# Attention and a mixture of experts: GpSimd's four scatters of a tile put behind both rotations, ScalarE's copies of the rows put at the end of its beat

## The diff under test

GpSimd waits for the slots and issues all four scatters of a tile after both rotations, where before two of them came at the beginning of its beat. ScalarE makes all four copies of the rows at the end of its beat, where before they stood around the copy of k. VectorE's wait for the scatters of the tile two before moves up to the first write into `rows`.

```diff
--- before.py
+++ after.py
@@ -436,14 +436,6 @@
                                          rows[:, q, k, :], None).then_inc(scattered[q], 16)
 
             def step(i, p, half, on):
-                if "E" in on:
-
-                    pool.wait_ge(rowvals_ready, i - 4)
-                    alone(pool)
-                    pool.wait_ge(slot_ready, i - 4)
-                    alone(pool)
-                    if "B" in on:
-                        dispatch(1 - p, range(2))
                 if "M" in on:
 
                     reached(pool, xh2_ready, i - 3)
@@ -459,7 +451,12 @@
                     reached(pool, qT_done, i)
                     rotate(i, q_sb, q_cos, q_sin, q_rot, qparts_ready, q_ready)
                 if "E" in on:
-                    dispatch(1 - p, range(2 if "B" in on else 0, TOPK))
+
+                    pool.wait_ge(rowvals_ready, i - 4)
+                    alone(pool)
+                    pool.wait_ge(slot_ready, i - 4)
+                    alone(pool)
+                    dispatch(1 - p, range(TOPK))
                 if isinstance(i, int) and i == 4:
 
                     pool.wait_ge(blank_rows, 16 * 8)
@@ -516,21 +513,10 @@
                     act.dma_start(ctxT[:, q, :], ctxT_d[:, bass.ds((i + 1) * P, P)]).then_inc(ctx_in[q], 16)
                 if "V" in on:
                     exp_group(i - 2, 3)
-                if "R" in on:
-
-                    if not isinstance(i, int) or i >= 6:
-                        act.wait_ge(scattered[p], 16 * TOPK * (half + -2))
-                    act.wait_ge(xh2_ready, i - 3)
-                    for k in range(2):
-                        a.copy(rows[:, p, k, 0:DIM], xh2[:, p, :])
                 if "A" in on:
                     act.wait_ge(kv_done, i + 1)
                     reached(act, kparts_ready, i)
                     a.copy(k_sb[:], ps_kv[:, 0:256]).then_inc(k_in, 1)
-                if "R" in on:
-                    for k in range(2, TOPK):
-                        m = a.copy(rows[:, p, k, 0:DIM], xh2[:, p, :])
-                    m.then_inc(rowvals_ready, 1)
                 if "M" in on:
 
                     act.wait_ge(shift_ready, i + 2)
@@ -586,6 +572,14 @@
                     a.copy(qT[:, p].rearrange("p c t -> p (c t)"), ps_q[:, 0:256]).then_inc(qT_ready, 1)
                 if "B" in on:
                     exp_group(i - 1, 2)
+                if "R" in on:
+
+                    if not isinstance(i, int) or i >= 6:
+                        act.wait_ge(scattered[p], 16 * TOPK * (half + -2))
+                    act.wait_ge(xh2_ready, i - 3)
+                    for k in range(TOPK):
+                        m = a.copy(rows[:, p, k, 0:DIM], xh2[:, p, :])
+                    m.then_inc(rowvals_ready, 1)
                 if "L" in on:
                     turned_x(i + 1)
 
@@ -833,7 +827,8 @@
                     ch.sync()
                     ch.after(v.scalar_tensor_tensor(jump[:], first_new[:, 0:EXPERTS], float(HALF), block_end[:], ALU.mult, ALU.subtract))
                     ch.after(v.tensor_tensor(slot_e[:], place[:], block_end[:], ALU.add))
-                    dve.wait_ge(rowvals_ready, i - 3)
+                    if not isinstance(i, int) or i >= 6:
+                        dve.wait_ge(scattered[p], 16 * TOPK * (half + -2))
                     v.tensor_tensor(rows[:, p, :, COL_W], top8[:, 0:TOPK], rwsum[:, 0:1].to_broadcast([P, TOPK]), ALU.mult)
                     ch.sync()
                     ch.after(v.scalar_tensor_tensor(spill[:], place[:], 0.0, jump[:], ALU.is_ge, ALU.mult))
@@ -851,8 +846,6 @@
                     ch.sync()
                     link(v.tensor_reduce(slot_k[:], slot_ke[:], AX.X, ALU.add))
 
-                    if not isinstance(i, int) or i >= 6:
-                        dve.wait_ge(scattered[p], 16 * TOPK * (half + -2))
                     v.tensor_copy(slot_i[:, p, :], slot_k[:]).then_inc(slot_ready, 1)
                 return ch.n
 
```

## The program it belongs to

```python
x = x + xattn(layernorm(x), ctx, pos, pos, Wq, Wkv, Wout, bout)
h = layernorm(x)
top_v, top_i = top_k(softmax(h @ gate_weight.T), 4)
top_v = top_v / clip(top_v.sum(-1), 1e-12)
out = x + sum over the chosen experts e of  top_v * ((silu(h @ gate_e.T) * (h @ up_e.T)) @ down_e.T)
```

## The kernel as it stood

| what | us |
|---|---|
| median of three runs | 524.24 |
| the profiled execution's own time | 520.8 |
| its span | 518.6 |
| busy PE / DVE / ACT / POOL over the span | 381.3 / 313.4 / 260.3 / 239.5 |
| 157 to 185 us, two beats: busy PE / DVE / ACT / POOL of 28 | 24.23 / 24.12 / 17.67 / 17.85 |
| a beat, from one `rstd` (159.49) to the next (173.71) | 14.2 |
| one scatter's issue on GpSimd (mean of 64) | 0.98 |
| two copies of the rows on ScalarE (L525) | 0.70 |

### One profiled run, no edit

One profiled execution on the slowest core, in us unless ns is written; L12 is line 12 of the kernel. 1 busy time (PEld: TensorE's weight loads), 2 busy tenths in 40 slices (PEclk: granted clock), 3 DMA queues, 4 the chain that ended last, 5 costly groups with the idle time before them and its releaser, 6 DMA issues.

```text
span 518.6 us, 14215 instructions
## 1 busy us (share of the span) xinstructions
PE 381.3 (74%) x3904; PEld 278.7 (54%) x3904; DVE 313.4 (60%) x1102; ACT 260.3 (50%) x775; POOL 239.5 (46%) x318
## 2 busy tenths in 40 slices
PE   3799887888888998989412987788888888787300
PEld 2477655666666766657311655556666556555100
DVE  3366879878788879886661544444444444444087
ACT  4466646566566656653312555555556555555200
POOL 3433364566656655661452244444444444444400
PEclk9799999999899989985555899999999999999755
DMA  8999544234444111110124787667767666655299
GB/s 210 344 336 334 182 159 142 82 150 157 152 167 167 37 36 46 42 42 22 44 82 135 228 241 208 211 204 216 207 206 213 198 194 188 160 155 155 60 413 359
DMA packets 68141, 89.26 MB, mean 172 GB/s; under 512 B 10741, under 2 KB 60680, under 8 KB 67088
## 3 DMA queue, kind: packets, MB, share of 16 engines
q1 hardware_dynamic: 54944, 64.69, 41.1%
q0 software_dynamic: 7680, 16.93, 9.1%
q10 hardware_dynamic: 5488, 7.28, 3.9%
HBM read 57.07 MB, written 35.98 MB: 179 GB/s over the span
## 4 chain that ended last, share of the span: by engine, by line
PE 36%; DVE 17%; issue 16%; another core or an unknown queue 10%; ACT 9%; POOL 5%; DMA 3%; ACTq 3%; SPq 1%; POOLq 0%; DVEq 0%
PE bank L924 25%; PE bank L928 4%; PE bank L956 4%; ACT shared L613 3%; POOL rows_d L435 3%; PE bank L1077 3%; DVE hid L878 2%; ACT silu L620 2%; DVE shared L722 2%; DVE gu_sb L900 2%; POOL rstd L420 2%; ACTq L283 1%; DVE gu_sb L908 1%; DVE gu_sb L904 1%
## 5 line engine op out<-in xcount | busy, mean ns | idle before, releaser
L924 PE MATMUL bank<-shared 128*64 128x18 f32 (+2 forms) x2304 | 151.9, 297 | 3.5 <-issue 0.8
L477 POOL DMA_INDIRECT res_d<-shared x96 | 94.2, 981 | 117.6 <-ACT shared L627 101.7
L924 PEld LDWEIGHTS bank<-shared 128*64 128x64 f32 (+1 forms) x2304 | 112.1, 139 | 32.1 <-issue 19.5
L435 POOL DMA_INDIRECT rows_d<-rows,slot_i x64 | 62.9, 983 | 69.1 <-DVE slot_i L856 54.2
L878 DVE SCALAR_TENSOR_TENSOR hid<-bank,shared,silu 128x96 f32<-128x96 f32 x96 | 30.5, 318 | 84.6 <-ACT silu L620 63.9
L928 PE MATMUL bank<-const,shared 128*128 128x128 f32 x288 | 53.0, 295 | 27.0 <-DMA shared<-rows_d 16.2
L613 ACT COPY shared<-gu_sb 128x384 f32 x96 | 48.5, 507 | 31.2 <-DMA ids<-rows_d 16.1
L716 DVE TENSOR_REDUCE mx<-bank 128x8 f32<-128x512 f32 x64 | 43.9, 686 | 32.3 <-PE bank L924 32.3
L928 PEld LDWEIGHTS bank<-const,shared 128*128 128x128 f32 x288 | 31.6, 145 | 48.3 <-issue 42.2
L866 DVE COPY shared<-bank 128x256 f32<-128x256 f32 x96 | 36.6, 420 | 33.4 <-issue 17.5
L620 ACT ACTIVATE silu<-bank 128x96 f32<-128x96 f32 x96 | 23.7, 247 | 64.8 <-remote 56.9
(11 more groups left out here) (118 smaller groups left out, 596.4 us busy)
## 6 DMA issues: line engine op xcount, KB each, us to landing
shared<-in_w SPq DMA_DIRECT2D x192, 96.0 KB
rows_d<-blank SPq DMA_DIRECT2D x8, 1560.0 KB, 12.2
shared<-rows_d SPq DMA_DIRECT2D x48, 260.0 KB
gu_sb<-in_gu SPq DMA_DIRECT2D x8, 1536.0 KB
gu_sb<-res_d SPq DMA_DIRECT2D x8, 512.0 KB, 11.8
gu_sb<-res_d ACTq DMA_DIRECT2D x8, 512.0 KB, 12.3
out<-gu_sb ACTq DMA_DIRECT2D x8, 256.0 KB, 8.7
x_all<-in_x SPq DMA_DIRECT2D x1, 1792.0 KB, 9.6
```

What stands on the lines that cost most here:

```text
L435: g.indirect_dma_start(rows_d, bass.IndirectOffsetOnAxis(ap=slot_i[:, q, k:k + 1], axis=0), rows[:, q, k, :], None).then_inc(scattered[q], 16)
L477: g.indirect_dma_start(res_d, bass.IndirectOffsetOnAxis(ap=xb[:, u // 2, u % 2, COL_DEST:COL_DEST + 1].bitcast(I32), axis=0), yb[:, u % NB ...
L924: return t.matmul(out, lhsT, rhs, start=start, stop=stop)
```

## Expected

The prediction took a beat of about 14 us shared by VectorE and TensorE to bound the kernel where the change acts. 524.2 - 3.4 = 520.8 us, with nothing counted for ScalarE's copies or the second half; range 515 to 526.5 us.

## Measured

Run time went up by 11.3%.

The changed kernel is slower: 583.14 us (median of ten runs, 578.93 to 590.65) against 523.73 us (519.22 to 525.83), a ratio of 1.113 with a 95% interval of 1.109 to 1.118. The profiled execution has a span of 577.6 us, 59.0 us more than before. All of it lies in the attention: the block numbers with which the second half begins are fetched at 338.17 us, before at 278.38 us, 59.8 us later.

A forecast was written before the change was run, and what follows sets the result against it.

The forecast's parts named there:

- GpSimd and ScalarE matter only where one of those two waits for them.: Attention beat of about 14 us: VectorE and TensorE share it; the other engines count only where one of these waits.
- Nothing on the path becomes shorter: Steady beat: second scatter ends at 173.60 us, variance for rstd is written at 173.62 us, so moving scatters gains nothing.
- 3.4 us gained from VectorE's waits for `rstd`: Five beats at the attention's start and end: VectorE waits 4.48 us behind scatters, of which 3.4 us would be saved.
- just fit: End of ScalarE's beat: four copies, 1.4 us in all, fill its 1.46 us idle before copying turned x; nothing counted.
- The strongest way to the other side: Copies overrun ScalarE's gap, delaying next x and last exponential 0.4 us in some 14 beats: about 530 us.
- A chance of 0.07 for slower: Whole kernel: the chance of 0.07 given to the changed kernel being slower by over 1%.

## Review

### Why the prediction was wrong

The kernel was forecast at 520.8 us, within 515 to 526.5 us, and took 583.14 us. The main cause: GpSimd's four indirect DMAs, sent one behind the other after the rotations, lie over the moment at which TensorE has turned the attention for the output projection, and its report of that reaches ScalarE only after the last of them. The report was up to 3.8 us late, against 1.5 us at most with two scatters and 0.03 us with none. TensorE then stands still for up to 3.6 us in a beat, its granted clock falls from 2.4 to 1.2 GHz, and ten beats take 199.7 us instead of 147.3. The Trainium skill's page "TensorE: Matmul & The Clock Gate" (Part 1, The HAM clock gate) says that the clock has just these two states and that idleness takes it to the lower one; the trace agrees, with stretches of 1.00, then 0.50 behind the idle time.

- **"GpSimd and ScalarE matter only where one of those two waits for them."** This is the step that failed. It took the waits of the semaphores for the whole of what one engine does to another. GpSimd's scatters act on TensorE's reports although no semaphore joins them. With the move of the scatters alone the kernel took 582.95 us, and with every scatter of the changed kernel replaced by a multiplication at the same place the report was never later than 0.04 us and the last tile's slots, VectorE's last work in the attention, were written at 272.58 us, 58.1 us earlier than in the changed kernel.
- **"Nothing on the path becomes shorter" in a steady beat.** The prediction saw that taking the two scatters from in front of `rstd` gains nothing there, since the variance is ready no earlier. This was right as far as it went, but it asked only what the scatters leave behind and not what they come to lie over. The trace of the kernel before had the answer: ScalarE's copy of the turned attention began 0.03 us after the transposes in a beat without scatters and 1.22 us after in a beat with two, right behind the second one. Its idle time is put down to TensorE there, and was read as TensorE's work, although that had ended 1.22 us earlier.
- **3.4 us gained from VectorE's waits for `rstd`.** This was the whole forecast gain, most of five waits behind the scatters. The waits went away, all of the 4.48 us, but no run shows the gain: without indirect DMAs and with the early `rstd` ten beats took 146.65 us, against 147.28 us in the kernel before, and the last tile's slots came 1.5 us later than there (272.58 and 271.11 us). TensorE's clock was lower in that run (0.93 against 0.98 from 85 to 230 us), so what the waits are worth at the same clock stays open.
- **ScalarE's four copies "just fit" into its idle 1.46 us.** This was right. They took 1.32 to 1.34 us, and with their move alone the kernel took 524.05 us, a ratio of 0.9997 (0.993 to 1.007).
- **The strongest way to the other side** was seen in the copies overrunning their gap, which would give about 530 us. The direction was right, the cause wrong, and so the size too. A chance of 0.07 for slower priced only a delay of some tenths in each beat. A TensorE that stands still pays twice, once for the wait and once for the clock: with idle matmuls put into the wait the clock stayed at 2.4 GHz and ten beats took 173.2 us, so about half or more of the 52.4 us that the change added to them is the clock's.

What stays open is which part of an indirect DMA holds the reports back, GpSimd's writing of it or the transfers that follow. No run parted the two. The trace shows only that the reports don't wait for the transfers to end: three of them came at 162.04 to 162.15 us, and the last scatter's first recorded signal that data has landed at 162.465 us. Open too is what takes the clock down where no report is late, as in three stretches of 6.8 us in the kernel without indirect DMAs.

### What to carry to other kernels

Before indirect DMAs are gathered into one run, look at what TensorE finishes meanwhile: in this kernel two scatters in that place cost little that the runs could show, and four in a row cost 11%. The sign in a trace is an engine that starts well after the end of the matmul that it is said to have waited for, in the beats with scatters and not in those without. Where TensorE's idle time grows by microseconds in a beat, price the clock as well as the wait.

### What the runs showed of the hardware

- A matmul's report can be late while its work is done. The trace's record of semaphore updates in the changed kernel has the reports of three groups of transposes, whose rows begin at 157.86, 158.11 and 158.33 us, at 162.044, 162.086 and 162.145 us, 0.04 and 0.06 us apart. At full clock the second and third group take 0.38 and 0.60 us, so all three had long been done, and they came together. (The profile models the ends of matmuls; that TensorE gets past the transposes is shown by the run with 16 idle matmuls put in behind them: 24 of their 32 rows ran while the report was still out.)
- Not every report is held to the end of the scatters. In the kernel before, the two reports of the matmuls that end at 165.96 us came at 166.650 and 167.401 us, and those of the transposes behind them from 168.096 us on; in the changed kernel one came at 160.597 us, while the fourth scatter was being issued. With the scatters' move alone five came together, from 180.123 to 180.316 us.
- While its reports were late TensorE worked on, but not without end: with these idle matmuls in the wait it stopped after 20 to 25 of their 32 rows, stood still for 0.4 to 0.9 us, and went on when the reports came.
- ScalarE's signal to TensorE wasn't held in the same stretch: TensorE's transposes started 0.14 us after ScalarE's exponential had ended (157.72 to 157.86 us), while the second scatter was being issued.
- A late report has an uneven price: reports 0.5 to 1.5 us late in eight beats of the kernel before cost little that the runs could show (ten beats took 147.28 us, and 146.65 us at a lower clock without scatters), and reports up to 3.8 us late cost 5.2 us a beat, the clock's share included.
- In most of the changed kernel two kinds of beat alternate. In one the clock is full until TensorE stands still and the report of the turned attention is 2.3 to 3.8 us late; in the next the clock is at half for most of the beat and that report is 0.4 to 1.4 us late, since the transposes come only under the last scatter (182.66 us, last scatter until 183.40, copy at 184.43). Both take about 20 us, but for one beat of 16.85.
